# Pad rows stored around the early row loads, three shared tiles behind the experts, row numbers copied by VectorE, and a new order of the lists in front

## The chip, the cores and the metric

One core of a Trainium2 chip runs the kernel. The metric is the time of the device in microseconds; the median of three runs is taken.

## The reference, cut to what matters

A pre-norm block on x of shape (4, 1024, 128): local attention over three neighbours with 16 heads, then a mixture of 8 experts, of which each token uses 2, with one shared expert beside them.

```python
x = x + attn(layernorm(x))    # xp = x Wp'; q, k, v from xp; softmax over i-1, i, i+1; Wo
logits = xf @ router_w.T + router_b
sel_w, sel_idx = top_k(softmax(logits), 2); sel_w /= sel_w.sum()
ffn(x, w1, b1, w2, b2) = gelu(x @ w1.T + b1) @ w2.T + b2        # 128 -> 512 -> 128
x = x + ffn(xf, shared...) + sum_e comb[:, e] * ffn(xf, spec_e...)
```

All products with float32 accuracy are made from two parts (hi and lo), three matmuls for one.

## The kernel before, in words

**Front.** The four batches of 1024 tokens go through a pipeline of stages. Each engine has a list written out by hand, one call per stage and batch, and works it off in order; semaphores join the lists. For batch c: `stats1_batch`, `scale1` (GpSimd, reciprocal root), `norm1_first` (VectorE, batch 0) or `norm1_half` (ScalarE), `project` and `evacuate`, `products`, `score`, `softmax_shift`, `exp_scores`, `softmax`, `probs_high`, `probs_low`, `spread_probs` and `weigh` (8 groups), `out_project`, `residual` (two halves, after `add_bo`, a DMA of GpSimd that adds a bias), `stats2`, `scale2`, `norm2_half`, `transpose2` and `transposed2`, `router`, `choose` (VectorE, both experts of each token), `rank`, `place` (row positions), `gate`. Then `scatter(c)` on GpSimd: 16 indirect DMAs of 128 rows each write the batch's tokens, twice, into `rows_by_expert` in DRAM, one region per expert. Beside this the weights are split: SyncE loads 18 raw pieces, ScalarE makes the high part (`high_parts`), GpSimd the low part by a subtraction of 128x512 (`low_parts`, L499), and SyncE stores both (`keep_parts`).

**Slot tiles.** The expert loop works on 23 tiles of 512 rows. For each: `load_rows` and two `load_weights` (SyncE), four transposes, 12 matmuls up, GELU (ScalarE) and the split into high and low (VectorE), 12 matmuls down, four transposes back, `gated` (VectorE), and in `put_tile` a copy of the row numbers and four indirect DMAs (GpSimd). TensorE's order in slot i is: transposes of tile i+1, up of i, back of i-2, down of i-1. Row load k waits until the transposes of tile k-2 have freed its buffer. Tiles 0 to 4 (`EARLY` = 5) need only batches 0 to 2 scattered; before the loads of slot 2 SyncE waits for batch 3's scatter and for all pad stores. A pad store writes 512 rows of a tile `pad_rows` behind the last row of an expert's region; a ninth goes to an own region, `PAD_ROW`.

**Shared tiles.** The shared expert works on the 8 tiles of 512 tokens. `shared_up`, `shared_gelu`, `shared_split`, `shared_down`, `shared_out`, `shared_back`, `shared_add` are its stages. `SH_BEFORE` = 6 of them are spread over the end of the front and the start of the experts, the last two come behind the loop. At the end SyncE reads the expert outputs back, VectorE adds them to x (two adds per group of 512 tokens, 8 groups), and each group is stored.

## Time and profile before

| | us |
|---|---|
| median of three runs (379.75 to 382.15) | 380.39 |
| profiled execution | 382.9 |
| its span, first to last instruction | 381.1 |
| TensorE's mean granted clock | 0.944 of full speed |
| TensorE / VectorE / ScalarE / GpSimd busy | 310.4 / 284.4 / 201.7 / 214.4 |

The chain of work that ended last is 51% TensorE, 21% VectorE, 4% DMA and 2% SyncE's queue. DMA landing times are counted from the issue. A row of a timeline is: start, duration, engine, line, operation, output and inputs, count, and in brackets the idle time before it and what ended it. Times of the profile belong to one execution.

### The profile page before, as it was taken

To read this page: it belongs to the slowest core of one execution; us is meant where nothing else is said; L and a number is where in the kernel's file an instruction comes from. 1 tells how busy PE (TensorE), PEld (TensorE's weight loads), DVE (VectorE), ACT (ScalarE), POOL (GpSimd) and SP (SyncE) were. 2 spreads that over 40 slices of the span, in tenths; PEclk is the share of its full clock that TensorE was granted. 3 is DMA by queue.
4 is the path that set the end of the run, shared out by engine and by line. 5 is a ranking of instruction groups with operands and counts; after the bars stand their busy time and mean duration, and the time that the engine had idled before them with its cause. 6 is when DMAs were issued, how large, how long until landed. Compare 5 with 4: busy or idle time off the path is not lost.

```text
span 381.1 us, 6143 instructions
## 1 busy us (share of the span) xinstructions
PE 310.4 (81%) x1528; PEld 239.2 (63%) x1528; DVE 284.4 (75%) x739; ACT 201.7 (53%) x366; POOL 214.4 (56%) x240
## 2 busy tenths in 40 slices
PE   2488999597986987995379999999999999967820
PEld 2234776463674875783268888888888888756610
DVE  2854689989799999789238787878787878753765
ACT  1285847142422425587055777777676768653700
POOL 7552722437783767787400366666667676767500
PEclk9999999988996999899599999999999999998985
DMA  5932790825122111699628778887787878420099
GB/s 149 275 83 83 203 341 10 255 103 215 58 111 105 51 49 45 214 176 142 131 81 229 230 237 246 249 249 227 234 246 224 255 232 240 155 71 2 1 345 317
DMA packets 50793, 65.45 MB, mean 172 GB/s; under 512 B 5693, under 2 KB 38976, under 8 KB 50769
## 3 DMA queue, kind: packets, MB, share of 16 engines
q1 hardware_dynamic: 44480, 54.21, 49.2%
q0 software_dynamic: 5568, 10.61, 10.1%
q10 hardware_dynamic: 720, 0.36, 0.5%
q8 instruction: 9, 0.15, 0.2%
q14 instruction: 16, 0.12, 0.1%
HBM read 43.76 MB, written 23.22 MB: 176 GB/s over the span
## 4 chain that ended last, share of the span: by engine, by line
PE 51%; DVE 21%; issue 4%; DMA 4%; SPq 2%; ACT 2%; DVEq 0%; ACTq 0%
PE bank L1531 6%; PE bank L1529 6%; PE bank L1530 6%; PE bank L1546 6%; PE bank L1544 5%; PE bank L1545 5%; DMA xs<-rows_by_expert 4%; PE bank L1506 3%; PE bank L1512 3%; DVE cand L980 2%; PE bank L1338 2%; DVE rows L959 2%; DVE arena L917 1%; DVE x_all L1278 1%; PE bank L1318 1%
## 5 line engine op out<-in xcount | busy, mean ns | idle before, releaser
L607 POOL DMA_INDIRECT expert_outputs<-y_sb,y_row x92 | 94.7, 1029 | 72.3 <-DVE y_sb L1241 48.8
L826 ACT ACTIVATE h_sb<-bank,b_tile 128x512 f32<-128x512 f32 x92 | 61.7, 701 | 42.6 <-PE bank L1546 41.0
L523 POOL DMA_INDIRECT rows_by_expert<-rows,pos x64 | 68.1, 1064 | 26.3 <-issue 18.3
L1259 DVE TENSOR_TENSOR h_lo<-h_sb,h_hi 128x512 fp32r<-128x512 f32 x92 | 63.3, 691 | 22.7 <-ACT h_hi L828 18.6
L1544 PE MATMUL bank<-h_hi,work 128*128 128x512 f32 x92 | 38.7, 420 | 0.0
L1529 PE MATMUL bank<-work 128*128 128x512 f32 x92 | 38.1, 414 | 0.0
L1546 PE MATMUL bank<-h_hi,work 128*128 128x512 f32 x92 | 36.9, 402 | 0.0
L1545 PE MATMUL bank<-h_lo,work 128*128 128x512 f32 x92 | 36.5, 396 | 0.0
L1531 PE MATMUL bank<-work 128*128 128x512 f32 x92 | 36.2, 394 | 0.0
L1530 PE MATMUL bank<-work 128*128 128x512 f32 x92 | 36.0, 391 | 0.0
L828 ACT ACTIVATE h_hi<-bank,b_tile 128x512 fp32r<-128x512 f32 x46 | 31.9, 694 | 0.0
L686 ACT ACTIVATE h_sb<-bank,sb_sb 128x512 f32<-128x512 f32 x32 | 22.0, 699 | 15.8 <-PE bank L1391 15.8
L1307 PE MATMUL bank<-arena,wcomb 128*128 128x512 f32 x48 | 25.3, 645 | 2.3 <-ACT arena L715 2.3
L1318 PE MATMUL bank<-arena,score_mask 128*128 128x384 f32 x64 | 23.6, 518 | 3.8 <-DVE soft L887 2.2
L689 ACT ACTIVATE h_hi<-bank,sb_sb 128x512 fp32r<-128x512 f32 x28 | 19.5, 696 | 12.5 <-PE bank L1403 12.5
L717 ACT ACTIVATE arena<-bank,bcomb 128x512 f32<-128x512 f32 x24 | 16.1, 682 | 17.7 <-PE bank L1307 17.6
L1338 PE MATMUL bank<-attn_sb,arena 128*128 128x128 f32 x192 | 24.6, 288 | 0.4 <-DVE arena L917 0.4
L1506 PE MATMUL bank<-ident,xs 128*128 128x128 f32 x92 | 14.3, 280 | 12.4 <-DMA xs<-rows_by_expert 10.4
L1257 DVE CAST h_hi<-h_sb 128x512 fp32r<-128x512 f32 x46 | 19.7, 429 | 6.1 <-PE bank L1546 5.0
L1338 PEld LDWEIGHTS bank<-attn_sb,arena 128*128 128x128 f32 x192 | 23.9, 204 | 0.5 <-DVE arena L917 0.5
L1016 DVE TENSOR_TENSOR h_lo<-h_sb,h_hi 128x512 fp32r<-128x512 f32 x32 | 21.1, 687 | 0.4
L1506 PEld LDWEIGHTS bank<-ident,xs 128*128 128x128 f32 x92 | 11.5, 143 | 15.8 <-DMA xs<-rows_by_expert 10.9
(182 smaller groups left out, 710.7 us busy)
## 6 DMA issues: line engine op xcount, KB each, us to landing
work<-expert_weights SPq DMA_DIRECT2D x46, 512.0 KB
expert_weights<-work SPq DMA_DIRECT2D x16, 512.0 KB, 4.3
xs<-rows_by_expert SPq DMA_DIRECT2D x23, 262.0 KB, 3.9
arena<-expert_outputs SPq DMA_DIRECT2D x6, 512.0 KB, 6.1
h_sb<-ew_t SPq DMA_DIRECT2D x10, 256.0 KB, 5.4
rows_by_expert<-pad_rows SPq DMA_DIRECT2D x9, 262.0 KB, 7.6
x_all<-x SPq DMA_DIRECT2D x4, 512.0 KB, 5.4
x_all<-bo POOLq DMA_DIRECT2D x4, 512.0 KB, 6.3
```

The lines of the kernel that those rows point to most:

```text
L523: g.indirect_dma_start(xg[:, :], bass.IndirectOffsetOnAxis(ap=pos[:, c * TB + t:c * TB + t + 1], axis=0), rows[c % 2][:, t, :], None).then ...
L607: g.indirect_dma_start(yg[:, :], bass.IndirectOffsetOnAxis(ap=y_row[par][:, j:j + 1], axis=0), y_sb[par][:, j, :], None, bounds_check=last ...
L826: last = a.activation(h_sb[:, c, :], bank[UP[c]][:, :], ACT.Gelu_apprx_tanh, bias=bias)
L1259: v.tensor_tensor(h_lo[:, c, :], h_sb[:, c, :], h_hi[:, c, :].bitcast(fp32), ALU.subtract).then_inc(ph.h_lo, 1)
L1338: last = m.matmul(bank[5 + half][:, t * D:(t + 1) * D], weighted[half][:, n, t * P:(t + 1) * P], wo_sb, start=(n == 0), stop=(n == NEIGH - 1))
L1506: last = m.transpose(bank[TIN][:, j * P:(j + 1) * P], xs[kpar][:, j, 0:D], ident[:, :])
L1529: m.matmul(to, w_hi, hi, start=True, stop=False)
L1530: m.matmul(to, w_hi, lo, start=False, stop=False)
L1531: m.matmul(to, w_lo, hi, start=False, stop=True).then_inc(ph.up, 1)
L1544: m.matmul(bank[DOWN][:, :], w_hi, h_hi[:, c, :], start=(c == 0), stop=False)
L1545: m.matmul(bank[DOWN][:, :], w_hi, h_lo[:, c, :], start=False, stop=False)
L1546: m.matmul(bank[DOWN][:, :], w_lo, h_hi[:, c, :], start=False, stop=(c == FC - 1))\
```

## The change

SyncE stores the ninth pad (`PAD_ROW`) right behind the weights, and the eight others in two halves: four between row loads 1 and 2, four behind row load 2. The pad tile is filled early in GpSimd's list. `SH_BEFORE` becomes 5; the three tiles behind the loop are interleaved (up of the next between the parts of the one before), and the expert outputs are added in the order 0 to 7, group 0 ahead of the last shared add. The row numbers of a tile are copied by VectorE behind `gated`; semaphore `y` counts two per tile. The calls in the lists of all five engines in front of the expert loop get a new order, and TensorE gets three waits that this order needs. The lists of ScalarE and TensorE, and VectorE's beyond the lines shown, are left out here.

```diff
-        SH_BATCH = SEQ // SLOT
-        SH_BEFORE = SH_TILES - SH_BATCH
+        SH_AFTER = 3
+        SH_BEFORE = SH_TILES - SH_AFTER
...
 
+            sp.wait_ge(pad_ready, 1)
+            sp.dma_start(xg[PAD_ROW:PAD_ROW + SLOT, :].rearrange("(j p) c -> p j c", p=P),
+                         pad_rows).then_inc(pad_out, 16)
...
 
+            def store_pads(experts):
+
+                sp.wait_ge(ends_known, 1)
+                for e in experts:
+                    row = sp.value_load(pad_at[0:1, e:e + 1], min_val=e * REGION, max_val=e * REGION + TOKENS)
+                    sp.dma_start(xg[bass.ds(row, SLOT), :].rearrange("(j p) c -> p j c", p=P),
+                                 pad_rows).then_inc(pad_out, 16)
+
             load_weights(sp, 0, 0, 0)
             load_weights(sp, 0, 0, 1)
             load_weights(sp, 1, 1, 0)
-            sp.wait_ge(ends_known, 1)
-            sp.wait_ge(pad_ready, 1)
-            for e in range(EXPERTS):
-                row = sp.value_load(pad_at[0:1, e:e + 1], min_val=e * REGION, max_val=e * REGION + TOKENS)
-                sp.dma_start(xg[bass.ds(row, SLOT), :].rearrange("(j p) c -> p j c", p=P),
-                             pad_rows).then_inc(pad_out, 16)
-            sp.dma_start(xg[PAD_ROW:PAD_ROW + SLOT, :].rearrange("(j p) c -> p j c", p=P),
-                         pad_rows).then_inc(pad_out, 16)
             for c in range(BATCHES - 1):
                 sp.wait_ge(scattered[c], 16 * 2 * TB)
             load_rows(sp, 0, 0)
             load_rows(sp, 1, 1)
+            store_pads(range(EXPERTS // 2))
             load_rows(sp, 2, 0)
+            store_pads(range(EXPERTS // 2, EXPERTS))
             for i in range(4):
                 if i == EARLY - 3:
...
-            for g in Y_ORDER:
+            for g in range(Y_GROUPS):
                 sp.dma_start(y_back[g], yg[g * 8 * P:(g + 1) * 8 * P, :]
                              .rearrange("(t p k) d -> p t (k d)", p=P, k=2)).then_inc(y_in[g], 16)
-            for n, g in enumerate(Y_ORDER):
-                sp.wait_ge(summed, n + 1)
+            for g in range(Y_GROUPS):
+                sp.wait_ge(summed, g + 1)
                 sp.dma_start(out_view(g), x_all[:, g * 4:(g + 1) * 4, :]).then_inc(out_done, 16)
...
+            add_bo(0)
             scale1(1)
+            low_parts(1)
+            link(g.memset(pad_rows[:, :, :], 0.0))
             scale1(2)
+            add_bo(1)
+            low_parts(2)
             scale1(3)
-            add_bo(0)
+            low_parts(1)
+            link(g.memset(pad_rows[:, :, D:D + 1], float(PAD_TOKEN)))
+            low_parts(1)
+            add_bo(2)
+            g.memset(pad_rows[:, :, D + 1:D + 2], -1.0).then_inc(pad_ready, 1)
+            low_parts(1)
+            scale2(0)
+            low_parts(5)
+            number_rows(0)
+            rows_ready(0)
+            scatter(0, range(0, 1))
             low_parts(4)
-            add_bo(1)
-            low_parts(4)
-            add_bo(2)
-            number_rows(0)
-            scale2(0)
+            scatter(0, range(1, 5))
             add_bo(3)
-            low_parts(7)
-            rows_ready(0)
-            scatter(0, range(TB))
-            low_parts(3)
+            scatter(0, range(5, 7))
+            low_parts(2)
+            scatter(0, range(7, 8))
+            low_parts(1)
             number_rows(1)
             rows_ready(1)
-            scatter(1, range(TB))
+            scatter(1, range(0, 8))
             number_rows(2)
-            link(g.memset(pad_rows[:, :, :], 0.0))
-            link(g.memset(pad_rows[:, :, D:D + 1], float(PAD_TOKEN)))
-            g.memset(pad_rows[:, :, D + 1:D + 2], -1.0).then_inc(pad_ready, 1)
             rows_ready(2)
-            scatter(2, range(TB))
+            scatter(2, range(0, 8))
             number_rows(3)
...
                 if runs(i, 2, SLOT_TILES):
-                    wait(pool, ex.y_out[par], (half - 1) * 16 * SJ)
-                    pool.wait_ge(ex.idx, k + 1)
-                    g.tensor_copy(y_row[par][:, :], y_rows[:, bass.ds(k * SJ, SJ)]).then_inc(ex.row, 1)
-                    pool.wait_ge(ex.row, k + 1)
-                    pool.wait_ge(ex.y, k + 1)
+                    pool.wait_ge(ex.y, 2 * (k + 1))
...
-            evacuate(1, range(3, 5))
-            high_parts(1)
-            evacuate(1, range(5, 7))
-            high_parts(1)
+            evacuate(1, range(3, 7))
             norm1_half(2, 0)
+            norm1_half(2, 1)
             high_parts(2)
             evacuate(1, range(7, 8))
             high_parts(1)
-            norm1_half(2, 1)
-            evacuate(2, range(0, 1))
             exp_scores(1)
...
-            for i in range(SH_BEFORE, SH_TILES):
+            shared_gelu(SH_BEFORE)
+            for i in range(SH_BEFORE + 1, SH_TILES):
                 shared_gelu(i)
-            for i in range(SH_BEFORE, SH_TILES):
-                shared_out(i)
+                shared_out(i - 1)
+            shared_out(SH_TILES - 1)
...
             stats1_batch(0)
-            stats1_batch(1)
             norm1_first(0)
...
             link(v.tensor_copy(rw_parts[:, 0, :], rw_sb))
             v.tensor_tensor(rw_parts[:, 1, :], rw_sb, rw_parts[:, 0, :].bitcast(fp32), ALU.subtract)\
                 .then_inc(rw_split, 1)
+            stats1_batch(1)
             stats1_batch(2)
             shift1(1)
...
+            weigh(0, 0, 1, 2, 3)
             products(1, 0)
-            weigh(0, 3, 4, 5)
             products(1, 1)
             residual(0, 0)
+            weigh(0, 4)
+            shift1(2)
+            weigh(0, 5)
+            stats2(0, 0)
+            shift1(3)
             weigh(0, 6, 7)
-            stats2(0, 0)
             softmax_shift(1)
             softmax(1)
             residual(0, 1)
...
             choose(1)
             residual(2, 1)
             weigh(3, 0)
+            stats2(2, 1)
             place(1)
-            weigh(3, 1)
-            stats2(2, 1)
-            weigh(3, 2)
...
                 def gated():
                     k = i - 2
                     dve.wait_ge(ph.tout, k + 1)
+                    dve.wait_ge(ph.idx, k + 1)
                     dve.wait_ge(ph.gate, k + 1)
                     wait(dve, ph.y_out[par], (half - 1) * 16 * SJ)
                     v.scalar_tensor_tensor(y_sb[par], y_gate[:, bass.ds(k * SJ, SJ)].unsqueeze(2).to_broadcast([P, SJ, D]),
                                            0.5, bank[TOUT][:, :].rearrange("p (j d) -> p j d", j=SJ),
                                            ALU.add, ALU.mult).then_inc(ph.y, 1)
+                    v.tensor_copy(y_row[par][:, :], y_rows[:, bass.ds(k * SJ, SJ)]).then_inc(ph.y, 1)
...
-            for i in range(SH_BEFORE, SH_TILES):
+            def token_sums(*groups):
+                for g in groups:
+                    dve.wait_ge(sh.y, g + 1)
+                    dve.wait_ge(y_in[g], 16)
+                    part = x_all[:, g * 4:(g + 1) * 4, :]
+                    v.tensor_tensor(part, y_back[g][:, :, 0:D], part, ALU.add).then_inc(second_in, 1)
+                    dve.wait_ge(second_in, g + 1)
+                    v.tensor_tensor(part, y_back[g][:, :, D:2 * D], part, ALU.add).then_inc(summed, 1)
+
+            shared_split(SH_BEFORE)
+            for i in range(SH_BEFORE + 1, SH_TILES):
                 shared_split(i)
-            for i in range(SH_BEFORE, SH_TILES):
-                shared_add(i)
-            dve.wait_ge(sh.y, SH_TILES)
-            for n, g in enumerate(Y_ORDER):
-                dve.wait_ge(y_in[g], 16)
-                part = x_all[:, g * 4:(g + 1) * 4, :]
-                v.tensor_tensor(part, y_back[g][:, :, 0:D], part, ALU.add).then_inc(second_in, 1)
-                dve.wait_ge(second_in, n + 1)
-                v.tensor_tensor(part, y_back[g][:, :, D:2 * D], part, ALU.add).then_inc(summed, 1)
+                shared_add(i - 1)
+            token_sums(0)
+            shared_add(SH_TILES - 1)
+            token_sums(*range(1, Y_GROUPS))
...
+                if i == 1:
+                    pe.wait_ge(weighted_v, GROUPS * BATCHES)
...
+                if i == 0:
+                    pe.wait_ge(routed, 2)
+                if i == 2:
+                    pe.wait_ge(xt_lo_done, 2 * BATCHES)
                 if i == SH_BEFORE:
-                    pe.wait_ge(ex.y, SLOT_TILES)
+                    pe.wait_ge(ex.y, 2 * SLOT_TILES)
...
-                    wait(pe, ph.y, i - 2)
+                    wait(pe, ph.y, 2 * (i - 2))
...
-            for i in range(SH_BEFORE, SH_TILES):
+            shared_up(SH_BEFORE)
+            shared_up(SH_BEFORE + 1)
+            shared_down(SH_BEFORE)
+            for i in range(SH_BEFORE + 2, SH_TILES):
                 shared_up(i)
-            for i in range(SH_BEFORE, SH_TILES):
-                shared_down(i)
-                shared_back(i)
+                shared_back(i - 2)
+                shared_down(i - 1)
+            shared_back(SH_TILES - 2)
+            shared_down(SH_TILES - 1)
+            shared_back(SH_TILES - 1)
```

SyncE's order of instructions from the first weights to row load 2: `pad_rows` are the pad stores, `xs` the row loads. Before:

```order
L422 DMA work<-expert_weights 128x1024
L449 TENSOR_LOAD pad_at [waits pad_ready,ends_known]
L449 ISA x2
L450 ISA
L450 DMA rows_by_expert<-pad_rows 128x4x131
...
L452 DMA rows_by_expert<-pad_rows 128x4x131
L431 TENSOR_LOAD slot_row [waits scattered2,scattered1,scattered0]
...
L432 DMA xs<-rows_by_expert 128x4x131
```

In the change, from the same place on:

```order
L423 DMA work<-expert_weights 128x1024
L432 TENSOR_LOAD slot_row [waits scattered2,scattered1,scattered0]
...
L433 DMA xs<-rows_by_expert 128x4x131
...
L448 TENSOR_LOAD pad_at [waits ends_known]
...
L449 DMA rows_by_expert<-pad_rows 128x4x131
...
L432 TENSOR_LOAD slot_row [waits ex_gate,ex_idx,ex_tin]
```

Row loads 0 and 1 moved from behind nine pad stores to ahead of them; row load 2 stands behind four, row load 3 behind eight.

GpSimd's order from the root of batch 0's second norm (`rstd`) to the scatters of batch 1; `work<-` are the low parts. Before:

```order
L511 TENSOR_SCALAR rstd<-mv 128x8 [waits stat2,pool_step]
L512 TENSOR_TENSOR rstd<-rstd,half_neg 128x8 [waits pool_step]
L492 DMA x_all<-bo 128x1024 [waits norm1]
L499 TENSOR_TENSOR work<-h_sb,work 128x512 [waits raw_hi] x2
L499 TENSOR_TENSOR work<-yt,work 128x512 [waits raw_hi] x2
L499 TENSOR_TENSOR work<-h_sb,work 128x512 [waits raw_hi] x3
L523 DMA rows_by_expert<-rows,pos 37376x131 [waits gates,routed,norm2]
L523 DMA rows_by_expert<-rows,pos 37376x131 x15
L499 TENSOR_TENSOR work<-h_sb,work 128x512 [waits raw_hi]
L499 TENSOR_TENSOR work<-yt,work 128x512 [waits raw_hi] x2
```

In the change:

```order
L515 TENSOR_TENSOR rstd<-rstd,half_neg 128x8 [waits pool_step]
L502 TENSOR_TENSOR work<-h_sb,work 128x512 [waits raw_hi] x4
L502 TENSOR_TENSOR work<-yt,work 128x512 [waits raw_hi]
L520 IOTA rows 128x8
L526 DMA rows_by_expert<-rows,pos 37376x131 [waits routed,gates,norm2,pool_step]
L526 DMA rows_by_expert<-rows,pos 37376x131
L502 TENSOR_TENSOR work<-yt,work 128x512 [waits raw_hi]
L502 TENSOR_TENSOR work<-h_sb,work 128x512 [waits raw_hi] x3
L526 DMA rows_by_expert<-rows,pos 37376x131 x8
L495 DMA x_all<-bo 128x1024 [waits norm1]
L526 DMA rows_by_expert<-rows,pos 37376x131 x4
L502 TENSOR_TENSOR work<-h_sb,work 128x512 [waits raw_hi]
```

Seven low parts ahead of the first scatter and three behind the last became five ahead, four behind the first two scatters, two behind fourteen and one behind all.

## Rows read from the trace of the kernel before

**Rows 1.** The page, part 1: busy us (share), instructions, by engine.
```profile
PE 310.4 (81%) x1528; PEld 239.2 (63%) x1528; DVE 284.4 (75%) x739; ACT 201.7 (53%) x366; POOL 214.4 (56%) x240
```
**Rows 2.** Two stretches: length, busy by engine (PE, PEld, DVE, ACT, POOL), clock, DMA, GB/s.
```profile
182.00:184.00 2.00, 0.00 (x0) 0.00 (x0) 0.00 (x0) 0.00 (x0) 1.68 (x2) 0.50 1.05 178
...
200.00:300.00 100.00, 100.00 (x498) 82.42 (x498) 79.60 (x174) 70.55 (x122) 58.08 (x67) 1.00 0.80 235
```
**Rows 3.** The chain that ended last: start us, us, what (L1506: row transposes).
```profile
173.33 14.09 DMA xs<-rows_by_expert
...
191.90 0.23 PE bank L1401
...
204.97 0.44 PE bank L1506 x4
...
211.40 0.44 PE bank L1506 x4
```
**Rows 4.** Timeline of TensorE around the first row transposes.
```profile
169.83 0.39 PE L1403 MATMUL bank<-h_hi,sw 128*128 128x512 f32 x1
...
187.47 1.12 PE L1506 MATMUL bank<-ident,xs 128*128 128x128 f32 x4 [10.44 <-DMA xs<-rows_by_expert]
```
**Rows 5.** Lines of SyncE: L450 (eight pads), L452 (ninth), L432 (row loads).
```profile
L450 SPq DMA_DIRECT2D rows_by_expert<-pad_rows x8: 372/373/412, 161.9 to 171.2; - x8
...
DMA to landing us min/median/max: 4.3/7.0/10.3
...
DMA to landing us min/median/max: 14.3/14.3/14.3
...
DMA to landing us min/median/max: 2.9/3.9/12.7
```
**Rows 6.** Timeline of VectorE in front.
```profile
12.68 2.14 DVE L878 TENSOR_SCALAR arena<-x_all,mv,rstd 128x128 f32<-128x128 f32 x8
...
110.73 3.53 DVE L980 TENSOR_TENSOR cand<-lg,m 128x64 f32<-128x64 f32 x1
...
119.53 0.86 DVE L932 BATCH_NORM_STATS2 st<-x_all 128x6 f32<-128x128 f32 x4
120.43 0.64 DVE L936 BATCH_NORM_AGGREGATE mv<-st 128x2 f32<-128x6 f32 x8
```
**Rows 7.** Single lines: duration ns min/median/max, first and last start us, forms.
```profile
L980 DVE TENSOR_TENSOR cand<-lg,m x8: 224/226/4529, 67.1 to 156.2; 128x64 f32<-128x64 f32 x8
...
L945 DVE TENSOR_SCALAR rstd<-guess x3: 171/173/1189, 84.7 to 141.5; 128x8 int32<-128x8 int32 x3
...
L948 DVE TENSOR_TENSOR square<-rstd x9: 166/167/1181, 85.9 to 142.9; 128x8 f32<-128x8 f32 x9
...
L601 POOL COPY y_row<-y_rows x23: 183/217/600, 187.7 to 353.6; 128x4 int32 x16, 128x4 int32<-128x4 int32 x7
```
**Rows 8.** Timeline of GpSimd: roots (L506, L512), low parts (L499), scatters (L523).
```profile
9.37 1.68 POOL L506 TENSOR_TENSOR rstd<-rstd,half_neg 128x8 f32<-128x8 f32 x1
...
58.31 1.67 POOL L512 TENSOR_TENSOR rstd<-rstd,half_neg 128x8 f32<-128x8 f32 x1
...
67.47 2.85 POOL L499 TENSOR_TENSOR work<-h_sb,work 128x512 fp32r<-128x512 f32 x2
...
119.90 0.99 POOL L523 DMA_INDIRECT rows_by_expert<-rows,pos  x1 [5.57 <-DVE pos L1005]
...
143.03 0.99 POOL L523 DMA_INDIRECT rows_by_expert<-rows,pos  x1 [1.28 <-ACT rows L651]
...
163.50 1.50 POOL L523 DMA_INDIRECT rows_by_expert<-rows,pos  x1 [0.30 <-issue]
```
**Rows 9.** Timeline at the end: last transposes, last shared add, last output add.
```profile
364.98 0.66 PE L1408 MATMUL bank<-ident,yt 128*128 128x128 f32 x4 [0.78 <-ACT yt L697]
...
365.67 0.69 DVE L1022 TENSOR_TENSOR x_all<-bank,x_all 128x512 f32<-128x512 f32 x1 [3.50 <-PE bank L1408]
...
376.42 0.69 DVE L1278 TENSOR_TENSOR x_all<-arena,x_all 128x512 f32<-128x512 f32 x1
```

More of the change, by code:

```diff
@@ L150, in preln_local_attention_moe @@
         y_back = [y.rearrange("p (t kd) -> p t kd", t=4) for y in y_back]
-        Y_ORDER = list(range(2, Y_GROUPS)) + [0, 1]
         warm = sb("warm", [P, 8])
@@ L298, in __init__ @@
                 self.gate = sem(f"{name}_gate")
-                self.row = sem(f"{name}_row")
                 self.go = sem(f"{name}_go")
@@ L1145, in _ @@
             norm2_half(1, 0)
+            norm2_half(1, 1)
             products(3, 0)
@@ L1199, in _ @@
             place(3)
+            shared_split(2, 1, 2)
             expert_ends()
-            shared_split(2, 1, 2, 3)
+            shared_split(2, 3)
+            slot_biases(0, EARLY)
+            shared_split(3, 0)
             shared_add(1)
-            shared_split(3, 0)
-            slot_biases(0, EARLY)
             shared_split(3, 1, 2)
+            late_tables()
             shared_add(2)
@@ L1414, in _ @@
             project(1, range(0, 5))
-            spread_probs(0, 0)
+            spread_probs(0, 0, 1)
             project(1, range(5, 6))
-            spread_probs(0, 1, 2)
-            project(1, range(6, 7))
-            spread_probs(0, 3)
-            project(1, range(7, 8))
-            spread_probs(0, 4)
+            spread_probs(0, 2, 3)
+            project(1, range(6, 8))
+            out_project(0, 0)
+            spread_probs(0, 4, 5)
             score(1, 0)
-            spread_probs(0, 5, 6)
-            out_project(0, 0)
-            spread_probs(0, 7)
+            spread_probs(0, 6, 7)
             score(1, 1)
@@ L1429, in _ @@
             project(2, range(2, 4))
-            spread_probs(1, 0, 1)
+            spread_probs(1, 0)
             project(2, range(4, 5))
-            spread_probs(1, 2)
-            project(2, range(5, 7))
-            spread_probs(1, 3, 4)
-            transpose2(0, 0, 1)
+            spread_probs(1, 1, 2)
+            project(2, range(5, 6))
+            spread_probs(1, 3)
+            project(2, range(6, 7))
+            transpose2(0, 0)
+            spread_probs(1, 4, 5)
+            transpose2(0, 1)
+            spread_probs(1, 6)
             project(2, range(7, 8))
-            spread_probs(1, 5, 6)
+            spread_probs(1, 7)
             router(0)
-            project(3, range(0, 1))
             out_project(1, 0)
-            spread_probs(1, 7)
-            project(3, range(1, 2))
+            project(3, range(0, 2))
             rank(0)
```

151 lines of the change are left out of this document (69 added, 82 removed).

## The prediction

> **What bounds the kernel now.** I read the page first. TensorE is busy 81% of the span, VectorE 75%, GpSimd 56% [rows 1]: no engine bounds the whole, so stages count. The table by stretches says which. From 200 to 300 us TensorE is busy 100.00 of 100, while VectorE has 79.60 [rows 2]. The expert loop is TensorE's own work, one slot tile per 6.43 us (T3, the transposes of tile 3's rows, start at 204.97, T4, those of tile 4, at 211.40 [rows 3]; less eight transposes, 0.88, that is 24 matmuls of 0.23), and the change can't shorten it. Three other stretches can move.
>
> First, ahead of the first expert tile. The chain of waits has row load 0, issued at 173.33 behind nine stores of pad rows, and it takes 14.09 us to land, until 187.42 [rows 3]. TensorE sits idle for 10.44 us until then, and starts slowly: the four transposes take 1.12 us [rows 4], against 0.44 for the same four in the loop [rows 3]. The granted clock had fallen to 0.50 from 182 to 184 [rows 2], the level of 1.2 GHz, and the chain's matmuls are back at 0.23 us from 191.90 [rows 3]. The 4.4 us of work in between would have taken half: 2.2 lost.
>
> Second, the front. VectorE's timeline has small operations that take far too long: cand 4.53 and 3.53 us instead of 0.23, two steps of a reciprocal root 1.19 and 1.18 instead of 0.17 [rows 6, 7]. GpSimd's timeline explains the first: at 67.47 it begins a run of three subtractions (the low parts of the weights) [rows 8], and the others meet such runs too. VectorE got on when such a run was over.
>
> Third, the end: the last transposes at 364.98, an add at 365.67, then 16 adds until 377.11 [rows 9], and the end of the span at 381.1.
>
> **The front, term by term.** The mark is place(1), which releases scatter(1). Scatters follow each other every 1.27 us: the 16 of batch 1 run from 119.90 to 140.6, those of batch 2 from 143.03 to 165.0 [rows 8]. Row load 0 needs batch 2's, so it goes with place(1).
> - Norm 1 of batch 0 starts at 12.68, behind the statistics of batch 1, though GpSimd's root is ready at 11.05 [rows 6, 8]. The statistics go behind it: -1.6.
> - choose(0): GpSimd's new list has five low parts directly behind the root of batch 0, which ends at 59.98 [rows 8]. Five of 1.28 us are done at 66.4, where cand now begins at 67.1 [rows 7]; all shift together. 4.53 - 0.23 = -4.3.
> - scale2(1): the two stretched steps, 1.19 + 1.18 - 0.17 - 0.17 = 2.0 [rows 7]. Four low parts stand behind the first two scatters of batch 0 and may reach into it. I take half, -1.0; ends 0 and 2.0.
> - choose(1): two low parts come before, the last waits for gate(1), thus for choose(1): 3.53 - 0.23 = -3.3.
> - place(1) gets half a batch of statistics ahead of it, 0.86 + 0.64 [rows 6]: +1.5.
> - ScalarE's norm of batch 2 now waits for a shift that stands behind residual(0, 0) on VectorE; high parts and an evacuation queue behind it. No row prices it; between 0 and one run of low parts (4.3) I take 1.2.
>
> Sum: -7.5, ends 0 and -12. The pad tile's memsets leave the place between scatters 1 and 2. With place(2) earlier by as much, the gap of 2.4 us (140.6 to 143.03) should be 0.6: -1.8.
>
> **The middle.** Without the pads row load 0 would now be issued at 168.0: last scatter until 163.50 + 1.50 [rows 8], landed by 167, 1.0 to read the register and issue. After: 168.0 - 9.3 = 158.7, landed 3.9 us later as in the loop [rows 5], at 162.6. TensorE ended the second layer of shared tile 3 at 170.06 (the last matmul's issue at 169.83 [rows 4]); carried along by 7.5 it arrives at 162.6. Tile 0 no longer waits. The removed shared tile is in this: it is among the work from 170.06 to 177.0.
>
> But the pads have not vanished. Eight store 2.1 MB on the same queue, four between row loads 1 and 2, four behind it. The first landed 4.3 us after its issue at 161.9, the eighth 10.3 after 171.2, at 181.5: the queue passed one per (181.5 - 166.2) / 7 = 2.18 us, beside scatters [rows 5]. The ninth, issued at 171.6, landed at 185.9 and row 0 behind it at 187.4, so 1.5 for a load. Row 1 lands at 164.1, four pads by 172.8, row 2 at 174.3. TensorE would want it at 162.6 + 0.44 + 0.44 + 2.8 + 0.44 + 2.8 + 0.44 = 170.0: a wait of 4.3. Four more pads 183.0, weights 2 (512 KB at 235 GB/s [rows 2], 2.1) 185.1, row 3 at 186.6. TensorE is done with slot 1 at 174.3 + 6.0 = 180.3: a second wait of 6.3 us, and with it the clock as at 187.47, 2.2 to 2.4 us. T4 comes at 186.6 + 6.43 + 2.4 = 195.4, against 211.40: **-16.0**. Late next would be row 4 and weights 3, 3.6 us behind row 3, with 8 us in hand. Bounds: pads at the 4.4 us of the ninth (185.9 - 181.5) cost 2.2 x 8 = 17.6 more; pads that delay nothing give T4 at 170.0 + 12.9 = 182.9.
>
> **The end.** The third shared tile costs TensorE 24 x 0.23 + 0.44 = 5.96 us before the last transposes. ScalarE's and VectorE's parts are hidden by interleaving. Group 0's two adds, 1.34, move ahead of the last shared add: -1.3. Seven groups still follow. **+4.6**. GpSimd ends its last scatters earlier without its copies, so the reads of expert outputs start earlier, but the sums wait for TensorE: worth nothing.
>
> **The loop.** 23 copies of 4 numbers per partition go to VectorE; GpSimd took 0.22 each [rows 7]. The loop leaves VectorE 20.4 of 100 us [rows 2], 1.3 per tile: hidden, 0. Without that cover 5 us. TensorE's doubled counts ask for nothing later.
>
> **Sum.** 381.1 - 16.0 + 4.6 = 369.7 of span, 11.4 less. The profiled execution took 382.9 us, 1.8 of it outside the span; the median of three runs is 380.39. So 380.39 - 11.4 = **369.0**.
>
> One rule of the Trainium skill bears on choose. "SBUF — State Buffer", section Who interferes with whom, says that a VectorE operation with two SBUF inputs and a GpSimd one that reads SBUF exclude each other for one instruction, whoever issues first. The trace agrees on the kind of operation and not on the length: cand, begun at 67.10, lost to subtractions begun at 67.47 and waited for three. By the rule a collision costs one instruction, 1.3 us, the two choose save 5 us less, and the sum would be 374.
>
> **Rivals.**
> - A, the pads delay nothing: row loads pass them, or they flow faster. T4 at 182.9 is 12.5 us better: 356.5, up to 364 for a part of it. Against it: load 0 landed behind the ninth pad [rows 3, 5]. Chance 0.12.
> - B, the front yields under 3 us, because new collisions (products, softmax) or ScalarE's wait take what choose frees. Row 0 then moves by 1.8 to 4.8, and the time is 374 to 377. For it: VectorE's list is a chain through all engines. Chance 0.20.
> - C, slower, through the pad queue: row loads 2 and 3 stand behind four and eight pads. At the ninth pad's 4.4 us each T4 comes at 195.4 + 17.6 = 213.0, and the time is 369.0 + 17.6 = 387. It decides from 2.18 + 11.4 / 8 = 3.6 us per pad. For it: weights and batch 3's scatters share the engines; against it: seven pads at 2.18 beside scatters. Chance 0.04.
> - D, each copy on VectorE waits for a scatter in issue, 1.27 us at most [rows 8]. That about equals the 1.3 in hand; with the copy itself it is 0.2 per tile too much, 23 x 0.2 = 5 us: 374. The same page of the Trainium skill speaks for it: a copy in a two-port mode and GpSimd's writing of descriptors exclude each other. No run here shows it yet. Chance 0.02.
>
> My forecast, 364 to 374: 0.62.
>
> **The numbers.** About 1% (3.8 us) is what a measurement of this kernel can tell from none. Faster by over 1%, below 376.6: forecast, A, D and half of B, 0.84. Within 1%: the rest of B and its mixtures with a slow pad queue, 0.12. Slower: C, 0.04. The range leaves out the fast part of A (0.08) and the slow end of B with C (0.10): 360 to 377.
>
> **What would show it.** place(1) near 111; scatters 1 and 2 without a gap; cand at 0.23 us throughout; row load 0 issued near 159 and landed in 4; T2 and T3 waiting 4 and 6 us for a DMA; T4 near 195; the last transposes 6 us further behind the loop's last than now, and 14 adds behind them. It is wrong if place(1) stays near 118, if softmax or products are stretched by GpSimd, or if T3 waits over 10 us or not at all.

## The result, and the profile after

| | before | after |
|---|---|---|
| median (runs) | 380.0 us (13) | 377.7 us (13) |
| profiled execution | 382.9 | 379.1 |
| its span | 381.1 | 377.4 |

The ratio is 0.992 (95% interval 0.989 to 0.995): 2.3 us faster by the medians, 2 to 4 by the interval, about 1% at most. The forecast was 369.0, its range 360 to 377. The profiled execution of the kernel before lies 2.9 us above its median and that of the changed kernel 1.4, so a gain read against the profile before can be larger than the gain in the medians: here 3.7 against 2.3. TensorE's mean granted clock is 0.935 in the profile after.

The page after, part 1, to be read against [rows 1]: the removed copies show on GpSimd, the longer norms do not show on VectorE.

```profile
PE 316.2 (84%) x1528; PEld 243.5 (65%) x1528; DVE 283.7 (75%) x764; ACT 201.1 (53%) x364; POOL 209.4 (56%) x217
```

The timeline of VectorE after, in front (L965 is norm 2, L948 the first step of VectorE's root, L986 cand, L1011 the last step of place), with rows that answer to [rows 6, 7]:

```profile
58.22 4.95 DVE L965 TENSOR_SCALAR rows<-x_all,mv,rstd 128x128 f32<-128x128 f32 x4 [0.42 <-POOL rstd L515]
...
71.14 0.23 DVE L982 TENSOR_TENSOR lg<-bank,rb_bc 128x64 f32<-128x64 f32 x1 [1.17 <-PE bank L1370]
...
71.91 0.23 DVE L986 TENSOR_TENSOR cand<-lg,m 128x64 f32<-128x64 f32 x1
...
81.65 4.45 DVE L948 TENSOR_SCALAR neg_half<-mv 128x8 f32<-128x8 f32 x1
...
88.48 2.14 DVE L965 TENSOR_SCALAR rows<-x_all,mv,rstd 128x128 f32<-128x128 f32 x8
...
111.25 0.23 DVE L986 TENSOR_TENSOR cand<-lg,m 128x64 f32<-128x64 f32 x1
...
117.47 0.21 DVE L1011 TENSOR_REDUCE pos<-sel 128x8 int32<-128x64 f32 x1
```

cand takes 0.23 us everywhere now, as forecast. But eight steps of a norm take 2.14 us undisturbed (88.48), and here the first four alone take 4.95; the first small step of the root takes 4.45 instead of 0.17 (x2 below). The root had been stretched before as well, in more steps than [rows 7] shows; VectorE's timeline before has this step beside its two:

```profile
83.56 1.12 DVE L944 TENSOR_SCALAR guess<-rstd 128x8 int32<-128x8 int32 x1
```

GpSimd's timeline after (L502 low parts, L526 scatters, against [rows 8]):

```profile
58.16 4.93 POOL L502 TENSOR_TENSOR work<-h_sb,work 128x512 fp32r<-128x512 f32 x4
70.54 1.27 POOL L502 TENSOR_TENSOR work<-yt,work 128x512 fp32r<-128x512 f32 x1 [7.45 <-ACT work L673]
...
81.12 1.29 POOL L502 TENSOR_TENSOR work<-yt,work 128x512 fp32r<-128x512 f32 x1
82.35 3.71 POOL L502 TENSOR_TENSOR work<-h_sb,work 128x512 fp32r<-128x512 f32 x3
...
118.55 0.98 POOL L526 DMA_INDIRECT rows_by_expert<-rows,pos  x1 [2.06 <-DVE pos L1011]
...
142.44 1.01 POOL L526 DMA_INDIRECT rows_by_expert<-rows,pos  x1 [3.44 <-ACT rows L659]
```

The low parts stand exactly beside both stretched places. place(1) ends at 117.7; scatter(1) begins at 118.55 instead of 119.90, and scatter(2) waits 3.44 us for ScalarE's gate(2).

TensorE pays for the first of them too. Its timeline after, and its stretch from 63 to 69 us (length, busy, clock, DMA, GB/s):

```profile
63.23 1.12 PE L1357 MATMUL bank<-ident,rows 128*128 128x128 f32 x4 [3.96 <-DVE rows L965]
```

```profile
63.00:69.00 6.00, 5.77 (x18) 4.65 (x19) 5.14 (x11) 1.27 (x3) 0.09 (x1) 0.50 1.01 377
```

It stands for 3.96 us until the first four norm steps are done, and the granted clock is then 0.50 of full speed, the level of 1.2 GHz.

TensorE's timeline after (L1515 row transposes, L1521 those of the results) and its chain of waits, against [rows 3, 4]:

```profile
169.50 0.60 PE L1515 MATMUL bank<-ident,xs 128*128 128x128 f32 x4
...
180.72 0.63 PE L1515 MATMUL bank<-ident,xs 128*128 128x128 f32 x4 [1.95 <-DVE work L1236]
...
193.80 1.12 PE L1515 MATMUL bank<-ident,xs 128*128 128x128 f32 x4 [5.34 <-DMA xs<-rows_by_expert]
...
343.23 0.66 PE L1521 MATMUL bank<-ident,yt 128*128 128x128 f32 x4 [0.78 <-ACT yt L841]
```

```profile
182.49 11.27 DMA xs<-rows_by_expert
193.80 1.12 PE bank L1515 x4
...
202.81 0.44 PE bank L1515 x4
```

Row tile 0 is no longer waited for. What holds row load 2 shows in the timelines of VectorE and SyncE (L1233 is the last reader of the buffer of row tile 0, L433 the row loads):

```profile
174.02 0.17 DVE L1233 TENSOR_TENSOR y_gate<-side,xs 128x4 f32<-128x4 f32 x1
```

```profile
175.13 0.40 SPq L433 DMA_DIRECT2D xs<-rows_by_expert  x1
```

Row tile 3 is waited for, and T4 (the transposes of row tile 4) comes at 202.81: 8.6 us earlier than 211.40 [rows 3], forecast 16.0. From T4, which starts at 202.64 in the timeline, it is 343.2 - 202.6 = 140.6 us to the last transposes of the loop, 138.9 before, and 34.2 to the end of the span, 31.0 before. -8.6 + 1.7 + 3.2 = -3.7, the difference of the spans.

### The profile page after: what moved, and what is told of

The parts are those of the page before. It is cut to its first block, busy times and chain, and to the rows that moved or that the text cites. A ratio compares the mean times of both kernels' runs of the same rounds, so it can differ in the third digit from the quotient of the medians.

```text
span 377.4 us, 6150 instructions
## 1 busy us (share of the span) xinstructions
PE 316.2 (84%) x1528; PEld 243.5 (65%) x1528; DVE 283.7 (75%) x764; ACT 201.1 (53%) x364; POOL 209.4 (56%) x217
## 4 chain that ended last, share of the span: by engine, by line
PE 46%; DVE 11%; issue 4%; DMA 3%; ACT 2%; SPq 2%; DVEq 0%; ACTq 0%
PE bank L1538 5%; PE bank L1540 5%; PE bank L1539 5%; PE bank L1555 5%; PE bank L1553 5%; PE bank L1554 5%; DMA xs<-rows_by_expert 3%; PE bank L1521 3%; PE bank L1515 2%; DVE h_lo L1022 2%; DVE x_all L1277 1%; PE bank L1400 1%; PE bank L1402 1%; PE bank L1401 1%; PE bank L1416 1%
## 5 line engine op out<-in xcount | busy, mean ns | idle before, releaser
L615 POOL DMA_INDIRECT expert_outputs<-y_sb,y_row x92 | 95.7, 1040 | 68.7 <-DVE y_row L1247 47.6
L526 POOL DMA_INDIRECT rows_by_expert<-rows,pos x64 | 69.1, 1080 | 29.7 <-issue 17.7
L1538 PE MATMUL bank<-work 128*128 128x512 f32 x92 | 40.3, 439 | 0.0
L1539 PE MATMUL bank<-work 128*128 128x512 f32 x92 | 38.1, 414 | 0.0
L1540 PE MATMUL bank<-work 128*128 128x512 f32 x92 | 38.0, 413 | 0.0
L1316 PE MATMUL bank<-arena,wcomb 128*128 128x512 f32 x48 | 27.2, 688 | 2.3 <-ACT arena L723 2.3
L1261 DVE CAST h_hi<-h_sb 128x512 fp32r<-128x512 f32 x46 | 19.8, 430 | 11.3 <-PE bank L1555 9.6
L697 ACT ACTIVATE h_hi<-bank,sb_sb 128x512 fp32r<-128x512 f32 x26 | 18.1, 695 | 13.8 <-PE bank L1418 13.8
L725 ACT ACTIVATE arena<-bank,bcomb 128x512 f32<-128x512 f32 x24 | 16.3, 684 | 14.4 <-PE bank L1316 14.1
L1347 PE MATMUL bank<-attn_sb,arena 128*128 128x128 f32 x192 | 23.4, 279 | 0.0
L1347 PEld LDWEIGHTS bank<-attn_sb,arena 128*128 128x128 f32 x192 | 22.9, 195 | 0.6 <-issue 0.5
L1540 PEld LDWEIGHTS bank<-work 128*128 128x128 f32 x92 | 18.6, 202 | 4.5
L1244 DVE SCALAR_TENSOR_TENSOR y_sb<-y_gate,bank 128x512 f32<-128x512 f32 x23 | 15.7, 681 | 7.1 <-PE bank L1521 5.6
```

The costliest lines, as they stand in the source:

```text
L526: g.indirect_dma_start(xg[:, :], bass.IndirectOffsetOnAxis(ap=pos[:, c * TB + t:c * TB + t + 1], axis=0), rows[c % 2][:, t, :], None).then ...
L615: g.indirect_dma_start(yg[:, :], bass.IndirectOffsetOnAxis(ap=y_row[par][:, j:j + 1], axis=0), y_sb[par][:, j, :], None, bounds_check=last ...
L1347: last = m.matmul(bank[5 + half][:, t * D:(t + 1) * D], weighted[half][:, n, t * P:(t + 1) * P], wo_sb, start=(n == 0), stop=(n == NEIGH - 1))
L1538: m.matmul(to, w_hi, hi, start=True, stop=False)
L1539: m.matmul(to, w_hi, lo, start=False, stop=False)
L1540: m.matmul(to, w_lo, hi, start=False, stop=True).then_inc(ph.up, 1)
```

## The experiments

Times are medians of 4 runs (x3 and x10: 10, x9: 9). The experiments ran on three chips, so ratios, each against the kernel before on the same chip, compare better than times; the changed kernel has 0.992.

**x1: pads 4 to 7 behind row load 4.**

```diff
             load_rows(sp, 2, 0)
-            store_pads(range(EXPERTS // 2, EXPERTS))
             for i in range(4):
                 if i == EARLY - 3:
                     sp.wait_ge(tables, 2)
+                    store_pads(range(EXPERTS // 2, EXPERTS))
                     sp.wait_ge(pad_out, 16 * (EXPERTS + 1))
```

> The changed kernel, with pads 4 to 7 stored behind row load 4 instead of behind row load 2. In the changed kernel row load 3 was issued at 182.49, behind those four pads, and landed 11.27 us later, at 193.76; TensorE waited 5.34 us for it and then ran about 5 us at the lower clock. Theory Q (the pads in the queue ahead of row load 3 are what the middle still loses): row load 3 is issued near 178 and lands within 5 us, the wait goes, and with it 2.3 us of slow clock; the fifth row tile is transposed near 195.2 instead of 202.8, and the time is 377.7 - 7.6 = 370. Theory W (something else is next in line, the weights of slot 2 or the scatters of batch 3 on the same engines): a wait of 4 us or more stays ahead of row tile 3 or moves to row tile 2 or 5, and the time is 375 to 378.

376.3 us, ratio 0.988 (0.984 to 0.993), not to be told from the changed kernel. Theory W, in a form of its own: the wait moved. TensorE's timeline of x1:

```profile
181.07 1.11 PE L1515 MATMUL bank<-ident,xs 128*128 128x128 f32 x4 [3.07 <-DMA xs<-rows_by_expert]
188.62 0.60 PE L1515 MATMUL bank<-ident,xs 128*128 128x128 f32 x4
195.03 0.60 PE L1515 MATMUL bank<-ident,xs 128*128 128x128 f32 x4
...
206.13 1.11 PE L1515 MATMUL bank<-ident,xs 128*128 128x128 f32 x4 [4.54 <-DMA xs<-rows_by_expert]
```

Row tile 3 (188.62) waits for nothing and T4 is at 195.03, as theory Q has it. But row load 5 must wait for the late pads, row tile 5 comes at 206.13, and row load 2 is late too (181.07). Both waits cost the clock as well: 1.11 us for four transposes.

**x2: nine low parts cut to 8 columns.** Most of these low parts stay zero; for that GpSimd also clears two tiles early in its list, in two memsets that are left out here.

```diff
-                g.tensor_tensor(lo, raw[n % RAWS], hi.bitcast(fp32), ALU.subtract).then_inc(raw_lo, 1)
+                w = SLOT if n < 6 or n > 14 else 8
+                g.tensor_tensor(lo[:, 0:w], raw[n % RAWS][:, 0:w], hi.bitcast(fp32)[:, 0:w], ALU.subtract)\
+                    .then_inc(raw_lo, 1)
```

> The changed kernel, but GpSimd's nine subtractions (low parts of the weight pieces 6 to 14) behind the first root and behind the first scatters of batch 0 work on 8 columns instead of 512, so that the low parts of those weights are mostly zero: a measurement of what these subtractions cost VectorE, not a usable kernel. Theory S (the collisions did not go away, they moved: norm 2 of batch 0 was stretched from 2.1 to some 6 us, and the first step of VectorE's root for batch 1 took 4.45 us instead of 0.17): both become short, choose(0) begins near 67 instead of 71.1, the root of batch 1 is done 7 to 8 us earlier, place(1) ends near 110 to 112 instead of 117.7, and the time is 370 to 373. Theory T (the front is held by TensorE and by VectorE's own work, whatever GpSimd does): the two operations become short too, but place(1) moves by under 3 us and the time is 375 to 378.

368.3 us, ratio 0.968 (0.963 to 0.972). VectorE's timeline of x2:

```profile
57.44 1.16 DVE L969 TENSOR_SCALAR rows<-x_all,mv,rstd 128x128 f32<-128x128 f32 x4 [0.41 <-POOL rstd L517]
...
64.28 0.21 DVE L986 TENSOR_TENSOR lg<-bank,rb_bc 128x64 f32<-128x64 f32 x1
...
74.77 0.17 DVE L952 TENSOR_SCALAR neg_half<-mv 128x8 f32<-128x8 f32 x1
...
94.98 2.52 DVE L904 TENSOR_TENSOR soft<-soft,inv 128x384 f32<-128x384 f32 x1
...
108.67 0.21 DVE L1015 TENSOR_REDUCE pos<-sel 128x8 int32<-128x64 f32 x1
```

place(1) ends at 108.9, 8.8 us before the changed kernel's, and the time falls by 9.4. TensorE has no stop ahead of its transposes and no low clock there either, so this gain is the collisions' with all that hangs on them. Theory S. At 94.98 one more collision is left, with the low parts that were not cut.

**x3: the pads alone, in the kernel before.** `store_pads`, the early ninth pad and the early memsets of the change, nothing else.

> The kernel before, with the pad rows alone changed: four stored behind row load 1, four behind row load 2, the ninth tile of them early, and the three memsets early in GpSimd's list; lists, shared tiles and the copy of row numbers as before. If this part does what I took it for: row load 0 is issued near 168.0 (last scatter of batch 2 landed) instead of 173.33 and lands in 4 us; row tile 0 near 172 instead of 187.47; row load 2 near 178, row load 3 behind its four pads lands near 196, and row tile 4 is transposed near 205 instead of 211.4: 380.0 - 6 = 374. If it does nothing without the lists: 380. If all of the measured gain of the whole change is this part and the rest cancels: 377.7.

377.9 us, ratio 0.994 (0.991 to 0.996). Row load 0 was issued at 168.03, row tile 0 came at 177.74 without a wait, row tile 3 waited for its load until 197.93, and T4 was at 205.95, 5.3 us earlier than before. The chain came out as the first case of the expectation has it, save for row tile 0, and the time as the third: the profiles of x3 and of the kernel before differ by 5.1 us in their spans, the medians by 1.8. By the ratios (0.994 and 0.992) the pads alone are worth about as much as the whole change.

**x4: shared tile 5 in front again.**

```diff
-        SH_AFTER = 3
+        SH_AFTER = 2
```

with tile 5's calls at the end of the lists in front and the tail's order of before. Group 0's two adds stayed ahead of the last shared add, which the expectation does not say.

> The changed kernel with two shared tiles behind the experts as before (the whole tail in the order of before) and shared tile 5 in front again. The tail gives back what the trace shows, 34.2 - 31.0 = 3.2 us from the last transposes of the loop to the end. Theory R (row tile 0 is transposed when TensorE gets there, and all later row loads hang on it): the tile adds 5.5 us ahead of it, row loads 2 and 3 and row tile 4 come 5.5 us later, and the time is 377.7 + 5.5 - 3.2 = 380.0. Theory G (TensorE's gaps of 10 us between row tiles 0 and 4 swallow the tile): 377.7 - 3.2 = 374.5.

373.7 us, ratio 0.981 (0.976 to 0.986), 4.0 us less than the changed kernel. TensorE's timeline of x4:

```profile
175.63 0.60 PE L1522 MATMUL bank<-ident,xs 128*128 128x128 f32 x4
...
195.91 1.11 PE L1522 MATMUL bank<-ident,xs 128*128 128x128 f32 x4 [3.23 <-DMA xs<-rows_by_expert]
...
203.79 0.60 PE L1522 MATMUL bank<-ident,xs 128*128 128x128 f32 x4
```

Theory G, nearly: row tile 0 comes 6.1 us later, T4 only 1.15 (203.79 against 202.64). Row load 3 was issued at 188.63 and took 7.3 us instead of 11.3. The tail is 5.2 us shorter, 29.0 from the last transposes of the loop to the end (31.0 before the change).

**x5: x4 with no pads between row loads 2 and 3.**

```diff
+            store_pads(range(EXPERTS // 2))
             for c in range(BATCHES - 1):
                 sp.wait_ge(scattered[c], 16 * 2 * TB)
             load_rows(sp, 0, 0)
             load_rows(sp, 1, 1)
-            store_pads(range(EXPERTS // 2))
-            load_rows(sp, 2, 0)
             store_pads(range(EXPERTS // 2, EXPERTS))
+            load_rows(sp, 2, 0)
```

> The kernel of x4 (shared tile 5 in front, two shared tiles behind the experts), with pads 0 to 3 stored ahead of row load 0 (in the time in which it waits for the scatters) and pads 4 to 7 between row loads 1 and 2, so that none stands between row loads 2 and 3. In x4 row load 2 was issued at 180.89 and row load 3 at 188.63; TensorE waited 3.2 us for the latter and transposed at 1.11 us for four, at the lower clock. Theory Q (what is left in the middle is pads between row loads 2 and 3): wait and low clock go, 3.2 + 2.3, and the time is 373.7 - 5.5 = 368. Theory W (the pads move, the bytes stay: they hold row load 0 beyond 175.6, or row load 2 lands late, or the weights of slot 2 or 3 are next): a new wait of 3 us or more on TensorE, and 372 to 375.

369.0 us, ratio 0.969 (0.963 to 0.975). Row tile 3 waits for nothing; row tile 2 waits 2.16 us for its load, at 184.87. Theory Q, less a small new wait. T4 is at 198.85, 4.9 earlier than in x4; another 1.6 of the 6.4 between the two profiles come at the loop's end, where the clock fell in x4 and not in x5 (see the loop, below).

**x6: the low parts in other places.**

```diff
             scale2(0)
+            pool.wait_ge(norm2, 2)
             low_parts(5)
...
-            scatter(0, range(0, 1))
-            low_parts(4)
-            scatter(0, range(1, 5))
+            scatter(0, range(0, 6))
+            low_parts(6)
             add_bo(3)
-            scatter(0, range(5, 7))
-            low_parts(2)
-            scatter(0, range(7, 8))
+            scatter(0, range(6, 8))
             low_parts(1)
```

> The changed kernel with all subtractions done, but in other places of GpSimd's list: the five behind scale2(0) begin only when both halves of norm 2 of batch 0 are done (VectorE then reads TensorE's banks), and the four behind the first scatters of batch 0 and the next two stand together behind the twelfth scatter, near 90 us. Theory S (where GpSimd subtracts decides the front): norm 2 and the root of batch 1 are short, as in x2, place(1) ends near 110 to 111, but softmax of batch 3 may be hit once (x2 had one such, 2.52 instead of 0.56); the time is 371, within 370 to 373. Theory T (x2 was fast for another reason, less traffic in SBUF or earlier stores of the weights): place(1) stays beyond 114 and the time is 375 to 378.

371.9 us, ratio 0.975 (0.969 to 0.982). scatter(1) begins at 112.03 instead of 118.55. Theory S, with all subtractions done. Three operations are still hit by one subtraction each: the first two steps on cand (1.30 and 1.21 us) and one step of the softmax (1.32).

**x7: x5 and x6 together.**

> x5 and x6 together, a version that should beat both kernels. If the middle's gain and the front's gain add up: 368 - 6.5 = 361.5. If they share a cause (a front that is over earlier only waits longer for the pads): no better than the faster of the two by more than 2 us, 366 or more.

363.2 us, ratio 0.955 (0.948 to 0.961), the best of all: 17.9 us less than the kernel before on that chip (381.05). The gains add up: x4, x5 and x6 took off 4.0, 4.7 and 5.8, and 377.7 less these is 363.2. TensorE's timeline of x7, four row tiles with no wait for a DMA:

```profile
169.34 0.60 PE L1520 MATMUL bank<-ident,xs 128*128 128x128 f32 x4
...
180.29 0.63 PE L1520 MATMUL bank<-ident,xs 128*128 128x128 f32 x4 [1.95 <-DVE work L1239]
...
186.25 0.60 PE L1520 MATMUL bank<-ident,xs 128*128 128x128 f32 x4
...
192.66 0.60 PE L1520 MATMUL bank<-ident,xs 128*128 128x128 f32 x4
```

**x8: gate(2) earlier.**

```diff
-            shared_gelu(1, (0, 1,))
             gate(2)
+            shared_gelu(1, (0, 1,))
```

> x7 with ScalarE's gate(2) ahead of the first two activations of shared tile 1 instead of behind them. In the changed kernel scatter(2) stood 3.44 us, waiting for this gate, from 138.8 to 142.44. If row load 0 holds the experts (as in the kernel before), the time falls by 2 to 3 us against x7. If TensorE reaches the first row tile later than its rows land, the gap between the scatters closes, row load 0 is issued 2 to 3 us earlier, and the time stays that of x7 within 1 us.

363.8 us, ratio 0.956 (0.950 to 0.963), as x7. GpSimd's timeline of x8 has the gap closed, and its stretches (length, busy, clock, DMA, GB/s) show what became of the gain:

```profile
129.27 0.97 POOL L526 DMA_INDIRECT rows_by_expert<-rows,pos  x1 [0.30 <-DVE pos L1011]
130.25 0.22 POOL L520 IOTA rows<- 128x8 f32 x1
130.75 0.98 POOL L526 DMA_INDIRECT rows_by_expert<-rows,pos  x1 [0.28 <-POOL rows L520]
```

```profile
176.00:180.00 4.00, 2.05 (x12) 1.58 (x10) 3.67 (x9) 2.31 (x5) 0.00 (x0) 0.89 0.50 162
180.00:184.00 4.00, 4.00 (x14) 3.20 (x13) 2.42 (x8) 0.43 (x1) 0.00 (x0) 0.68 0.57 168
```

Row tile 0 does come 2.2 us earlier (167.17 against 169.34), which neither case expected, but the granted clock falls to 0.68 from 180 to 184, and T4 is at 192.13 against 192.66. In x7 the clock stays at 1.00 over the same work.

**x9: the lists alone.** x4 with all nine pads ahead of the row loads, as before.

> The kernel of x4 (new lists, copy of row numbers on VectorE, two shared tiles behind the experts) with all nine pad stores ahead of the row loads again, as before: what the new lists are worth alone. From x5, pads are known at 158.1 (before: 160.99), so row load 0 stands behind nine pads and lands some 3 us earlier than in the kernel before. If the parts add up, the lists are what x4 (373.7) leaves after the pads alone (x3: -1.8 against its before): 380.4 - 4 = 376, with the first row tile transposed near 184. If the lists are worth the 1.3 us by which place(1) moved: 379. If the lists only pay together with the pads: 380.4.

377.1 us, ratio 0.989 (0.985 to 0.993). Row tile 0 waited 7.64 us for its load and came at 182.89, 4.6 earlier than the 187.47 of [rows 4]. 0.994 x 0.989 = 0.983, which is x4's 0.981: the parts add up. But x9 is not the lists in front alone. It keeps x4's tail, with group 0 added first, and from the last transposes of the loop to the end it takes 29.1 us instead of 31.0; T4 is at 208.72, 2.5 earlier than before. Of the 4.4 between the two spans 1.9 are the tail's.

**x10: the copy alone, in the kernel before.**

> The kernel before with the 23 copies of row numbers on VectorE and nothing else changed. The steady loop of the changed kernel runs at the pace of before (from row tile 4 to row tile 22: 115.5 us in both). So 380.4, within 1 us. If a copy waited for a scatter in issue, rival D of the prediction: 5 us more, 385.

379.7 us, ratio 0.997 (0.993 to 1.000). No cost. Rival D is out.

**x11: x7 with three shared tiles behind the experts.** x6 with x5's pads.

> x7 with three shared tiles behind the experts (the changed kernel's tail) and five in front: does the third tile pay once pads and subtractions are out of the way? In x7 TensorE goes from row tile 0 (169.34) to row tile 4 (192.66) in 23.3 us without waiting for a DMA. Theory Y (front is TensorE's): row tile 0 comes 5.5 us earlier, near 163.8, everything with it, and the tail costs 4: 363.2 - 1.5 = 361.7. Theory N (the front is the rows'): row load 0, issued at 159.1 behind pads 0 to 3, lands later than 163.8, and row load 2 behind pads 4 to 7 too; half of the 5.5 or more goes into these waits, and the time is 363.2 to 366.

365.0 us, ratio 0.962 (0.956 to 0.968). Theory N: row tile 0 comes 3.0 us earlier than in x7, T4 (190.00) 2.7, and the tail is 5.0 longer. The two ratios' intervals touch, so the third tile doesn't pay here, and no more is shown. TensorE's timeline of x11 has both waits.

```profile
166.34 0.66 PE L1513 MATMUL bank<-ident,xs 128*128 128x128 f32 x4 [1.65 <-DMA xs<-rows_by_expert]
...
177.59 0.66 PE L1513 MATMUL bank<-ident,xs 128*128 128x128 f32 x4 [2.15 <-DMA xs<-rows_by_expert]
```

**x12: the wait for norm 2 alone.** The changed kernel with the first added line of x6.

> The changed kernel with one wait more: GpSimd's five subtractions behind scale2(0) begin when norm 2 of batch 0 is done. Nothing else moves, so the four subtractions behind the first scatter still meet VectorE's root of batch 1. If both collisions cost on the path: about half of x6's gain (371.9 against 377.7) is here, 375. If one run of subtractions only hands the delay to the next (choose(0) earlier, but the root of batch 1 waits again): norm 2 is short, choose(0) begins 2 to 3 us earlier, place(1) too, 375 as well, with one stretched operation of about 4.4 left near 79. If the first was hidden: 377.7.

373.7 us, ratio 0.979 (0.974 to 0.984). One line is worth 4.0 us, more than the whole change. Norm 2 takes 1.12 + 1.10 us, and TensorE keeps the granted clock at 1.00 from 57 to 68. The five subtractions now meet cand instead. VectorE's timeline of x12 shows what stays:

```profile
65.17 1.29 DVE L987 TENSOR_TENSOR cand<-lg,m 128x64 f32<-128x64 f32 x1
66.50 1.20 DVE L988 TENSOR_TENSOR cand<-cand,rank_weight 128x64 f32<-128x64 f32 x1
...
78.30 3.10 DVE L949 TENSOR_SCALAR neg_half<-mv 128x8 f32<-128x8 f32 x1
```

## Why the prediction was wrong, by its own steps

**Norm 1 earlier, -1.6.** Right: it begins at 11.17 instead of 12.68, -1.5. The root of batch 0 ended 1.8 us earlier (56.51 + 1.67 against 59.98), so neither the shift of batch 2 on ScalarE (+1.2) nor anything else had cost the path up to there.

**choose(0), -4.3: the first step that failed.** cand itself fell as forecast, by luck: the fifth subtraction waited for ScalarE until 70.54 and was over at 71.81, 0.1 us before cand began; in x12 cand was hit. The prediction let five subtractions run from 59.98 to 66.4 and asked only who stands at their end. It did not ask who works beside them: the norm 2 that the same root releases. Its two halves of four steps took 4.95 + 1.10 = 6.05 us instead of 2.22 in x12, 3.8 more. Behind it TensorE, at half clock, needed 7.9 us from the transposes at 63.23 to the end of the router's product, 5.6 in x12: another 2.3. So cand began at 71.91, 4.8 later than the 67.10 of before [rows 7], and from the end of the root to the end of cand it is 13.96 us instead of 11.65: +2.3 where -4.3 was forecast. The collision moved; it did not go. x12 takes this one collision away and gains 4.0 us; x2 shows choose(0) near 64 without any.

**scale2(1), -1.0 between 0 and -2.0: the second.** Four subtractions hit the root, its first step took 4.45 us, and from that step to the norm it took 6.83 us, 5.78 before and 2.51 in x2: +1.05, outside both ends. The stretch of before had been read too small: beside it, too, ran four subtractions, and four of the root's steps were stretched (0.48, 1.12, 1.19 and 1.18, from 82.98 on), 3.3 us in all, of which the prediction counted two steps with 2.0. These rows also answer its sentence that VectorE got on when a run was over: here it got on after each subtraction.

**choose(1), -3.3.** Right, cand is 0.23 at 111.25. With the rest place(1) gained 1.3 us where 7.5 were forecast. That nothing but the collisions stood in the way, x2 shows: 119.0 - 108.9 = 10.1, inside the stated ends of 0 and -12. The terms' own ends add up to less, -3.4 and -9.7; the root alone gave 3.3 where its term ended at 2.0. x2's time, 368.3, is near the forecast of 369.0, in part by luck, since its front gained more than the 7.5 of the sum.

**The gap between scatters 1 and 2, -1.8.** Wrong: it grew from 2.4 to 3.6 (138.8 to 142.44), since gate(2) stands behind activations that wait for TensorE. x8 closes it and gains nothing in the end.

**The middle, -16.0.** T4 gained 8.6. The 7.4 missing are the front's: row load 0 was issued at 166.12, 7.4 behind the 158.7 of the forecast. Behind it nearly all held: row tile 0 without a wait, a wait of 5.34 for row load 3 (6.3 forecast), 1.12 us for its transposes at the lower clock. (x3, with the lists of before, issued row load 0 at 168.03, as the prediction has it.) The wait of 4.3 for row load 2 did not come. That load waits for three readers of row tile 0's buffer. TensorE's transposes were over at 170.1, but VectorE stood behind splits of a shared tile and read the gates only at 174.02, so the load was issued at 175.13, a wait that the prediction has nowhere; the four pads ahead of it had landed by 179.4, and row tile 2 then waited for VectorE, until 180.72. The landings of the eight pads were 1.5 to 2.3 us apart for the first four and 2.7 to 3.1 for the others: 2.18 was fair for the first, low for those that counted. So it is partly luck that issue to T4 came out as forecast (36.7 us): the pads took longer, and the weights and row load 3 behind them 2.6 instead of 3.6.

**The end, +4.6; the front's share of the tile.** The third shared tile cost TensorE 363.96 - 343.61 = 20.4 us against 14.4, +5.9 (5.96 forecast), and the adds gained 1.4 (1.3). The span ends 2.8 us behind the last add instead of 4.0, which made it +3.2. The output stores land 2.3 us behind their issue (median) instead of 5.3; in x10's one profile, where only the copies had moved, the span also ends 2.7 behind the last add. The prediction had put the copies' share of the end at nothing; what makes the difference no run separates. What it did not weigh is the other side: its own chain ends in the landing of row load 3, which a tile taken from TensorE does not move, so the +4.6 had no gain against it. x4 shows the removal worth 1.15 us at T4. So the move lost 4.0 us.

**The loop, 0.** Right (x10). The loop's end is 1.7 us longer: there the clock fell once more, to 0.50 from 330 to 332, behind a gap of 2.62 us; before the gap is 2.54 and the clock stays at 1.00. The same stretch, from that gap's end to the next transposes of results (327.35 to 337.45), takes 10.1 us in the profiles of the changed kernel, x1, x2, x4, x6 and x12, and 8.5 in those of the kernel before, x3, x5 and x7 to x11. No run says why.

**The rivals.** B (0.20) was the case: the front yields under 3 us, because of new collisions. It named products and softmax as the victims, and they were norm 2 and the root. It gave 374 to 377; 377.7 lies a little above: the loop's end cost 1.7, the end 1.4 less than forecast, and the medians differ by 1.4 less than the profiles. A, C and D did not occur. The chances of "faster by over 1%" add up to 0.86 and not 0.84 (0.62, 0.12, 0.02 and half of 0.20); nothing hangs on it. The rule that the prediction took from the Trainium skill, "SBUF — State Buffer", section Who interferes with whom, that a collision costs one instruction, holds where VectorE is stopped step by step (x12: 1.29 and 1.20), and not at 81.65, where one step of 0.17 us waited for the whole run. The same section of the Trainium skill names a second kind, which the prediction did not draw on: a one-input VectorE operation in a two-port mode, `tensor_scalar` among them, excludes GpSimd too. The trace agrees in that norm 2 and the root's first step, both stretched, are `TENSOR_SCALAR` rows with one input tensor; in which mode they ran no row says. The trace of before had such a row too, the 1.19 of L945 [rows 7]. With either beside GpSimd's new list, the step on choose(0) could have been seen to fail.

## What to carry to other kernels

When work that blocks another engine is moved, do not only take the collision away at the old place: lay the moved run beside the other engine's timeline at the new one, from its start to its end, and ask first about what the instruction just ahead of it has released. A run of filler work wants a wait that ties it to a stretch in which the neighbour works elsewhere, here in TensorE's banks. And before work is moved off a path, check which engine sets that path at the mark: a tile taken from an engine that then waits for a DMA is worth little there (1.15 us here), and is paid in full where it goes.

## What had not been expected of the hardware

- How long a stopped operation waits varies, and no run here says by what rule. Four norm steps got on one by one (4.95 us for four). The root's first step, met by the first of four subtractions, got on after that one in the kernel before (0.48 us) and waited for all four in the changed kernel (4.45).
- It goes both ways: beside VectorE's 128x1536 products (2.16 us instead of 1.75) GpSimd's four subtractions took 6.49 us in x12 instead of 4.93.
- A stop hands itself on through the clock: behind 3.96 us without work TensorE had 0.50 of its clock from 63 to 69 us, and lost 2.3 us more.
- The same short gaps can cost clock in one profile and not in another: with a gap of 1.95 us ahead of row tile 2 in both, the clock fell to 0.68 over 4 us in x8 and stayed at 1.00 in x7, and 1.6 of the 2.2 us gained ahead were lost.
